# Channel factors by a mask, seven mode banks, an earlier square root and one subtract on VectorE

**Profiler page.** How to read it: one execution, slowest core, us unless ns; L and a number is a source line. 1 busy time by engine, 2 the same in 40 slices (tenths; PEclk the granted TensorE clock), 3 DMA queues, 4 the chain that set the end, 5 groups by cost and what they waited for, 6 DMA issues and landing times. The chain is left out here.

```text
span 1171.6 us, 28650 instructions
## 1 busy us (share of the span) xinstructions
PE 1053.2 (90%) x11604; PEld 954.6 (81%) x11604; DVE 948.2 (81%) x2189; ACT 623.1 (53%) x1263; POOL 319.4 (27%) x213
## 2 busy tenths in 40 slices
PE   0699989999999989999989799999998999899675
PEld 0699989999999989999977688777777777777553
DVE  8478857877688847985768688899999999999985
ACT  5323353325423353212545477767777777777665
POOL 0344013430344013440122344432332332233000
PEclk9999999999999989999999799999999999899999
DMA  9565078614774078600001500002443444441244
GB/s 388 213 235 184 1 294 336 224 48 201 299 256 146 13 295 323 229 0 1 1 1 62 227 2 1 1 1 80 134 132 124 144 145 145 145 145 73 109 179 180
DMA packets 27454, 167.43 MB, mean 143 GB/s; under 512 B 3168, under 2 KB 3296, under 8 KB 11872
## 3 DMA queue, kind: packets, MB, share of 16 engines
q1 hardware_dynamic: 23904, 141.04, 33.2%
q10 hardware_dynamic: 3456, 25.17, 5.2%
HBM read 107.47 MB, written 58.72 MB: 142 GB/s over the span
## 5 line engine op out<-in xcount | busy, mean ns | idle before, releaser
L387 PE MATMUL ps<-Whi,conv_mem 128*128 128x128 f16 x2048 | 345.2, 220 | 8.0 <-POOL conv_mem L816 8.0
L388 PE MATMUL ps<-Wlo,conv_mem 128*128 128x128 f16 x2048 | 345.2, 220 | 0.0
L389 PE MATMUL ps<-Whi,conv_mem 128*128 128x128 f16 x2048 | 345.1, 220 | 0.0
L836 POOL TENSOR_TENSOR conv_mem<-x,conv_mem 128x512 f16<-128x512 f32 x128 | 148.6, 1161 | 311.6 <-ACT conv_mem L732 311.6
L387 PEld LDWEIGHTS ps<-Whi,conv_mem 128*128 128x128 f16 x2048 | 201.2, 98 | 8.6 <-POOL conv_mem L816 5.7
L388 PEld LDWEIGHTS ps<-Wlo,conv_mem 128*128 128x128 f16 x2048 | 201.2, 98 | 0.0
L389 PEld LDWEIGHTS ps<-Whi,conv_mem 128*128 128x128 f16 x2048 | 201.2, 98 | 0.0
L816 POOL TENSOR_TENSOR conv_mem<-conv_mem 128x1161 f16<-128x1161 f32 x32 | 74.3, 2322 | 252.8 <-ACT conv_mem L645 252.8
L533 PE MATMUL ps<-cst,work 128*128 128x256 f32 x512 | 137.8, 393 | 0.0
L545 PE MATMUL ps<-boxm,conv_mem 128*128 128x256 f16 x1024 | 133.2, 273 | 0.0
L952 DVE SCALAR_TENSOR_TENSOR x<-ps,small,x 128x1024 f32<-128x1024 f32 x64 | 82.2, 1284 | 57.1 <-PE ps L389 56.8
(11 more groups left out here) (215 smaller groups left out, 1925.2 us busy)
## 6 DMA issues: line engine op xcount, KB each, us to landing
x<-x_pairs SPq DMA_DIRECT2D x32, 1024.0 KB, 6.5
out<-x SPq DMA_DIRECT2D x32, 1024.0 KB, 5.2
x_dram<-x ACTq DMA_DIRECT2D x24, 1024.0 KB, 7.0
x<-x_dram SPq DMA_DIRECT2D x24, 1024.0 KB, 6.5
conv_mem<-x_blocks SPq DMA_DIRECT2D x32, 580.5 KB, 3.8
work<-x_blocks SPq DMA_DIRECT2D x32, 580.5 KB, 3.8
x<-coeff SPq DMA_DIRECT2D x8, 1024.0 KB, 6.1
cst<-const SPq DMA_DIRECT2D x1, 1290.0 KB, 21.9
```

The source lines that it names most:

```text
L387: mm(o, xh, Whi[:, d, :], start=d == 0, stop=False)
L388: mm(o, xh, Wlo[:, d, :], start=False, stop=False)
L389: last = mm(o, xl, Whi[:, d, :], start=False, stop=d == 3)
L836: gp.tensor_tensor(xlo[n % 4].rearrange("p r w -> p (r w)"), X[1 - n // C % 2][:, n % C, :, :].rearrange("p r w -> p (r w)"), xhi[n % 4].r ...
```

**Starting point.**

| what | value |
|---|---|
| time, median of 3 | 1171.81 us (1171.61 to 1172.1) |
| profiled execution: own time, span | 1173.42 us, 1171.6 us |
| mean granted TensorE clock | 0.979 |
| busy PE, DVE, ACT, POOL | 1053.2, 948.2, 623.1, 319.4 us |
| first conv matmul; images change at | 42.2 us; 174, 304, 436 us |
| end of the four images' stages | about 563 us |
| VectorE subtract of 128x512 to f16 (L1143) | 683 ns mean |
| mode matmul (L445), median | 275 ns |

**Computes.**

```python
x = x + conv3x3(gn(x), weight) + bias
x = x + irfft2(modes32x32(rfft2(gn(x))) * Wc)     # Wc = proj @ coeff, complex, mixes the channels
x = x + box_filter_17x17(gn(x))
x = x + wavelet_pyramid_3_levels(gn(x))

def gn(v, G=16, eps=1e-05):
    g = v.reshape(B, G, C // G, H, W)
    return ((g - mean(g)) / sqrt(var(g) + eps)).reshape(v.shape)
```

**Change tried.** The products that turned the factors into columns are gone. VectorE multiplies the factors of all 16 groups, which each partition holds, by the constant mask `gsel` (one where the group is that of the partition's channel), and sums them. The mask is loaded with the first constants. The mode groups use banks 0 to 6 in turn and then bank 4, and the waits that guard the banks are changed to fit. ScalarE makes the square root of the next image after row group 13 instead of 15, and its second high part after mode group 1 instead of 3; VectorE scales the second chunk after the first low part instead of the third. TensorE waits for the last row group's copy ahead of the third mode matmul instead of the first. ScalarE takes one square root of a constant at its start. The low part of the very first chunk is made by VectorE.

```diff
--- before.py
+++ after.py
@@ -159,7 +159,7 @@
         energy = parts[:, 0:64].rearrange("p (j e) -> p j e", j=8)
         energies = sb("energies", [P, 16])
         pcol = [sb(f"pcol{n}", [P, 4]) for n in range(2)]
-        rows = sb("rows", [1, 2, 4, C])
+        picked = sb("picked", [P, 2, G])
         work = sb("work", [P, 9216])
 
         raw = [a[:, CB * KP * e:CB * KP * (e + 1)].rearrange("p (w k) -> p w k", w=CB)
@@ -219,7 +219,7 @@
         norms = [norm2[:, :, :], of_bst1[:, 576:672].rearrange("p (n g) -> p n g", n=6)]
 
         ps = ctx.enter_context(nc.psum_tensor("ps", [P, 8, 512], F32))
-        ps_mean, ps_var, ps_col = ps[:, 7, 0:G], ps[:, 7, G:2 * G], ps[:, 7, 2 * G:2 * G + 2]
+        ps_mean, ps_var = ps[:, 7, 0:G], ps[:, 7, G:2 * G]
         x1_dram = nc.dram_tensor("x1_dram", (B - 1, K, C, 2, W), F32).ap()
 
         names = ("param_in const_in box_in proj_in setup_dve setup_pe bound_ready bound_done prod_done prod_high prod_low chain achain "
@@ -239,7 +239,7 @@
         stored = [sem(f"stored{k}") for k in range(B)]
 
         def sums_of(layer, i):
-            return {0: 6 * i, 1: 6 * i + 3, 3: 24 + i}[layer]
+            return {0: 4 * i, 1: 4 * i + 2, 3: 4 * B + i}[layer]
 
         def stds_of(layer, i):
             return {0: 2 * i + 1, 1: 2 * i + 2, 3: 8 + i + 1}[layer]
@@ -278,7 +278,7 @@
         PLACE = (0, 2, 1, 3)
 
 
-        MODE_BANK = (4, 5, 6, 2, 3, 4, 5, 6)
+        MODE_BANK = (0, 1, 2, 3, 4, 5, 6, 4)
 
         block = ctx.enter_context(nc.Block())
 
@@ -299,7 +299,7 @@
                 sp.dma_start(channels(0, g), x_pairs[0, :, 4 * g:4 * g + 4]).then_inc(x_in[0][g], 16)
             sp.dma_start(wraw, conv_w).then_inc(S["param_in"], 16)
             sp.dma_start(bias[:, :], conv_b).then_inc(S["param_in"], 16)
-            first = CONST["ident"][0]
+            first = CONST["gsel"][0]
             sp.dma_start(cst[:, first:], const[:, first:]).then_inc(S["param_in"], 16)
             for g in range(4, 8):
                 sp.dma_start(channels(0, g), x_pairs[0, :, 4 * g:4 * g + 4]).then_inc(x_in[0][g], 16)
@@ -362,16 +362,8 @@
                 pe.wait_ge(S["sums_ready"], sums_of(layer, i) + 2)
                 mm(ps_var, c("var"), st[:, 1, 0:G], start=True, stop=True).then_inc(S["sums_done"], 1)
 
-            def columns(layer, i):
-                pe.wait_ge(S["sums_ready"], sums_of(layer, i) + 3)
-                for a in range(2):
-                    last = mm(ps_col[:, a:a + 1], rows[0:1, a, :, :].rearrange("p a c -> p (a c)"), c("one")[0:1, 0:1],
-                              start=True, stop=True)
-                last.then_inc(S["sums_done"], 1)
-
             mean(0, 0)
             variance(0, 0)
-            columns(0, 0)
             for b in range(B):
                 h = b % 2
 
@@ -392,9 +384,10 @@
                 if b == 0:
                     conv(0, 0, True)
                 else:
+
+                    pe.wait_ge(S["xm_low"], b * 8 - 6)
                     conv(0, 0, False)
-
-                    pe.wait_ge(S["xm_low"], b * 8 - 3)
+                    pe.wait_ge(S["xm_low"], b * 8 - 4)
                 conv(1, 1, b == 0)
                 with pe.Fori(1, NCH // 2) as t:
                     for e in range(2):
@@ -419,15 +412,11 @@
                         mean(1, b)
                     elif n == 5:
                         variance(1, b)
-                    elif n == 9:
-                        columns(1, b)
                     if b + 1 < B:
                         if n == 12:
                             mean(0, b + 1)
-                        elif n == 14:
+                        elif n == 13:
                             variance(0, b + 1)
-                        elif n == 15:
-                            columns(0, b + 1)
                     if b == B - 1:
                         if n == 13:
                             pe.wait_ge(S["bound_ready"], 1)
@@ -436,12 +425,13 @@
                         elif n == 15:
                             pe.wait_ge(S["bound_ready"], 2)
                             mm(ps[:, 7, 384:385], c("one")[0:1, :], small[0:1, 21:22], start=True, stop=True).then_inc(S["bound_done"], 1)
-                pe.wait_ge(S["a_ready"], b * 16 + 16)
                 for ig in range(8):
-                    if ig >= 5:
-                        pe.wait_ge(S["xm_low"], b * 8 + ig - 4)
+                    if ig == 7:
+                        pe.wait_ge(S["xm_low"], b * 8 + 5)
                     for n in range(4):
                         wh, a = n // 2, n % 2
+                        if ig == 0 and n == 2:
+                            pe.wait_ge(S["a_ready"], b * 16 + 16)
                         last = mm(ps[:, MODE_BANK[ig], 0:128],
                                   A[:, wh, M * a + 4 * ig:M * a + 4 * ig + 4, :].rearrange("p i c -> p (i c)"),
                                   dw[:, wh, a, :], start=n == 0, stop=n == 3)
@@ -453,8 +443,8 @@
             for m in range(16):
                 if m % 2 == 0:
                     pe.wait_ge(x_in[0][m // 2], 16 + x_count(2))
-                if m == 1:
-                    pe.wait_ge(S["xm_low"], 29)
+                if m < 2:
+                    pe.wait_ge(S["xm_low"], 26 + 2 * m)
                 elif m == 2:
                     pe.wait_ge(S["xm_low"], 32)
                 if m >= 3:
@@ -628,6 +618,8 @@
             ident = ACT.Identity
             act.wait_ge(S["param_in"], 48)
 
+            act.activation(small[:, 13:14], c("one")[:, 0:1], ACT.Sqrt)
+
             def add_bias(b, ch):
                 act.wait_ge(S["counted"], b * C + ch + 1)
                 x = X[b % 2][:, ch, :, :]
@@ -671,8 +663,9 @@
                         add_bias(b + 1, n + 9)
                     elif more and 5 <= n < 15:
                         add_bias(b + 1, n + 7)
-                    if more and n == 15:
+                    if more and n == 13:
                         std(0, b + 1)
+                    elif more and n == 15:
                         conv_high(b + 1, 0)
                 for ig in range(8):
                     act.wait_ge(S["modes_done"], b * 8 + ig + 1)
@@ -680,7 +673,7 @@
                         act.wait_ge(S["dc_fixed"], b + 1)
                     act.activation(XM[:, 0, ig, :, b, :], ps[:, MODE_BANK[ig], 0:128].rearrange("p (m s) -> p m s", s=8), ACT.Copy,
                                    scale=pcol[1][:, 2:3]).then_inc(S["xm_high"], 1)
-                    if more and ig == 3:
+                    if more and ig == 1:
                         conv_high(b + 1, 1)
                 if more:
                     for ch in range(22, C):
@@ -811,6 +804,11 @@
             for b in range(B):
                 for q in range(NCH):
                     e = q % 2
+                    if b == 0 and q == 0:
+
+                        continue
+                    if b == 0 and q == 1:
+                        pool.wait_ge(S["lo_ready"], 1)
                     pool.wait_ge(S["hi_ready"], b * NCH + q + 1)
                     flat = [a.rearrange("p w k -> p (w k)") for a in (lo[e], raw[q % 4], hi[e])]
                     gp.tensor_tensor(flat[0], flat[1], flat[2], ALU.subtract).then_inc(S["lo_ready"], 1)
@@ -877,20 +875,20 @@
                 link(v.tensor_tensor(st[:, 7, 0:G], st[:, 7, 0:G], st[:, 5, 0:G], ALU.mult))
                 link(v.tensor_scalar(st[:, 7, 0:G], st[:, 7, 0:G], -0.5, 1.5, ALU.mult, ALU.add))
                 link(v.tensor_tensor(norm[:, 0, :], st[:, 6, 0:G], st[:, 7, 0:G], ALU.mult))
-                link(v.scalar_tensor_tensor(norm[:, 1, :], st[:, 4, 0:G], -1.0, norm[:, 0, :], ALU.mult, ALU.mult))
-                for a, src in enumerate((norm[0:1, 0, :], norm[0:1, 1, :] if layer == 0 else st[0:1, 4, 0:G])):
-                    for r4 in range(4):
-                        last = v.tensor_copy(rows[0:1, a, r4, :].rearrange("p (g c) -> p g c", c=2), src.unsqueeze(2).to_broadcast([1, G, 2]))
-                last.then_inc(S["sums_ready"], 1)
-                if meantime:
-                    meantime()
-                dve.wait_ge(S["sums_done"], n + 3)
-                link(v.tensor_copy(pcol[layer][:, 0:2], ps_col))
+                if layer == 0:
+                    link(v.scalar_tensor_tensor(norm[:, 1, :], st[:, 4, 0:G], -1.0, norm[:, 0, :], ALU.mult, ALU.mult))
+                else:
+                    link(v.tensor_copy(norm[:, 1, :], st[:, 4, 0:G]))
+
+                link(v.tensor_tensor(picked[:, :, :], norm[:, :, :], c("gsel").unsqueeze(1).to_broadcast([P, 2, G]), ALU.mult))
+                link(v.tensor_reduce(pcol[layer][:, 0:2], picked[:, :, :], AX.X, ALU.add))
                 v.tensor_scalar(pcol[layer][:, 2:3], pcol[layer][:, 0:1], XS if layer == 0 else MS, None, ALU.mult)
                 if layer == 1:
                     for a, src in enumerate((norm[:, 0, :], st[:, 4, 0:G], st[:, 5, 0:G])):
                         v.tensor_copy(kept[:, a, PLACE[i], :], src)
```

(10 more changed lines are left out.)

**Effect.** Run time went down by 1.4%.

The changed kernel takes 1155.4 us (median, 1153.81 to 1156.21) against 1171.71 us (1171.43 to 1172.1) before: ratio 0.9859, 95% interval 0.9842 to 0.9876, 16.3 us less. The forecast was 1155 us. The profiled execution has a span of 1154.1 us, 17.5 us less than the one before; that one was itself 1.7 us above its median.

The account below looks back on a forecast made before the run. TensorE was taken as the limit through the four conv stages, stopping only where an image begins, for the channel factors; 3.5 (start) + 12.5 (changes of image) + 0.6 (last image) = 16.6 us gave 1155 us, between 1148.5 and 1161.

Parts of the forecast that it names:

- The start: Ahead of the first conv: earlier square root, shorter way of the factors and first low part on VectorE save 3.5 us.
- The forecast's middle term: Ahead of the first conv: masked product and sum, about 0.45 us each, replace copies-to-read of 1.9 us; 1.5 go.
- The changes of image: At three changes of image: earlier factors and dropped column products save 4 us each, 12.5 with a little clock in the third.
- The collision: At changes of image: second scaling starts while GpSimd subtracts, where such a scaling took 3.06 us instead of 0.9.
- the forecast without a collision: Whole kernel, had the second scaling not run into GpSimd's subtract: 1150 us.
- banks and a lower clock: At changes of image: 64 mode matmuls took 9.04 us but need 7.1; the rest was put down to these two.
- The last image: In the last image, which has no change of image behind it: 0.6 us saved.
- The rival that ScalarE and VectorE would hold back the first conv chunks by 5 us: Each image's first conv chunks: 5 us later behind high parts, scalings and mode copies, four times, 1175 us; slower 0.02.

**Why the prediction was right.**

It forecast 1155 us (1148.5 to 1161); the kernel took 1155.4 us against 1171.71.

**The main cause.** TensorE is the limit through the conv, row and mode stages, and its one long stop in them was where an image begins, 3.09 us for the channel factors of the next image (it also waits 0.40 us for the variance in a row stage and 0.78 us ahead of the third conv chunk, before as after). The factors now arrive sooner, for two reasons: the square root is taken two row groups earlier, and the factors reach the partitions by a mask and a sum on VectorE. With the square root alone put back the kernel took 1166.0 us, 10.6 more, and an image from row stage to row stage again took as long as in the kernel before (130.7, 130.5, 132.0 us against 130.5, 130.5, 132.5; in the changed kernel 126.4, 126.4, 127.0). With the factors through TensorE again it took 1163.3 us, 7.9 more. Up to the coefficient products, where the touched part ends, the traces of these two are 13.9 and 9.9 us behind the changed kernel's, together more than the 18.4 us that the whole change saves there: they can't be added, since either one alone also brings back lost clock. The third part, the start, is read from the traces: the first conv matmul begins 3.47 us sooner. The earlier place of the second high part was not undone by itself, so its share is not shown.

**The start, forecast 3.5 us, measured 3.47.** Before, the load of the square root's table ran from 31.62 to 32.90 us, and the first operation behind the square root began at 33.22; now it begins at 32.42: 0.8 us. From the first copy of the factors to their first use as columns lay 34.76 to 36.82, 2.06 us; now 33.97 to 34.41, 0.44 us: 1.6 us. From the first high part's start to the first matmul went 3.69 us, now 2.63: 1.06 us. The forecast's middle term, 1.5 us, was right for a wrong reason: with 0.45 us for each of the two new operations, as it says, only 1.0 of the 1.9 us would go. They took 0.19 and 0.18 us, 0.44 together from start to use. The Trainium skill, page "ScalarE: Activation LUTs", section "What ACT_TABLE_LOAD costs", gives about 1283 ns for such a load, and the trace agrees with 1.28 us. Its section "Table sets: the hidden batching unit" says that cheap functions such as copy and identity are in every set; the trace agrees here, since after a square root as ScalarE's first operation no load shows ahead of the bias additions, the later square root or the high parts.

**The changes of image, forecast 4 us each, measured 4.1, 4.1 and 5.6.** The path forecast was: square root 3 us sooner, factors 4 us sooner, then some of it lost because VectorE's second scaling would run into GpSimd's subtract, and 0.6 us for the column products dropped within the row stage. Counted from the mean's product early in the same row stage, the square root came 3.9 us sooner (20.51 instead of 24.42) and the first use of the factors 5.1 us (22.79 instead of 27.90); 0.5 us of each is the product dropped within the row stage, so both steps were a little larger than forecast. The collision came too: the scaling took 2.55 us, ending 0.6 us after GpSimd's 2.40 us subtract, and TensorE idled 1.37 us ahead of the eighth mode group. With that scaling put ahead of the subtract it took 0.88 us, the idle time was gone, and the kernel took 1149.1 us, where the forecast without a collision was 1150. The size of the collision was taken from a scaling of 3.06 us, a little too high. The Trainium skill, page "SBUF — State Buffer", section "Who interferes with whom", says that VectorE and GpSimd share one port pair as an exclusive lock, and that the order of issue decides who is blocked. For the scaling issued second the traces agree: begun 0.5 us into the subtract it took 2.55 us, begun 2.0 us into it, in the kernel before, 0.97 us, and both ended 0.6 us after the subtract. The other order was not seen: put ahead, the scaling ended 0.38 us before the subtract began.

From the end of the last row group to the first conv matmul of the next image TensorE spent 12.5 us before and 9.1 now. Its idle time there fell from 3.09 to 1.63 us (0.26 ahead of the first group's third matmul, 1.37 ahead of the eighth group), 0.5 us of column products are gone, and the other 1.4 are the mode matmuls at full clock.

**A step that missed, inside a right sum.** The prediction gave the 1.9 us by which 9.04 us of modes exceeded 7.1 to "banks and a lower clock". The banks had almost no share. The granted clock in the first eight microseconds of those modes was 0.70 and 0.87, by an estimate 1.7 us. In its last image the kernel before ran the same 64 matmuls on the same five banks at 1.00 in 7.41 us, 1.6 less than 9.04. And with the five old banks put back into the changed kernel it took 1153.3 us, no slower than with seven, and an image was 0.5 us shorter. With the 3.09 us of idle time gone the clock stayed at 1.00, which repaid the 1.7 us; with the square root alone put back TensorE idled 4.55 us, and the clock behind it was 0.50. The new bank order has a price of its own: the eighth group shares bank 4 with the fifth, and so waits for the fifth low part, where before it waited for the third. With the old banks in the changed kernel the wait ahead of it was 0.30 us instead of 1.37, and the wait ahead of the first group 0.71 instead of 0.26.

**Terms that were mis-sized.** The third change of image gave 5.6 us, not a little over 4: its modes had run at 0.50 and 0.77, 2.9 us of clock in place of the 1.7 at the first, and all of that came back. The last image gave 1.2 us instead of 0.6: besides the column product, a wait of 0.38 us for the last row group's copy ahead of its modes is gone. Against these 1.8 us more stand 0.9 us less in the untouched part behind the coefficient products (610.3 us against 609.4; with one part of the change undone it took 607.7 to 608.1, so it varies by more than that from execution to execution) and 1.2 us by which the two profiled executions lie further apart than the medians. So the agreement to half a microsecond is partly luck; the path and the three large terms are not.

The rival that ScalarE and VectorE would hold back the first conv chunks by 5 us did not come true: between the last mode matmul and the third conv chunk TensorE waits 0.78 us in both kernels.

**What to carry to other kernels.**

Where the limiting engine stops only for one small chain, count back along that chain and see how early its first link can go: here undoing the move of one square root by two row groups cost more than undoing any other part that was tried. More buffers help only if a buffer was what was waited for; check which semaphore ends the wait before giving them, and check also which earlier item the reused buffer belongs to. Give VectorE its scalings before GpSimd starts on a long operation, not during it.

**What the runs showed of the hardware.**

The clock of TensorE turned a wait into more than its length, but not always. Idle times of 1.37 us left it at 1.00. Behind 2.40 us, with the factors through TensorE again, it stayed at 1.00 at the first change of image and was 0.80 and 0.77 in the two stretches of 4 us around the gap and behind it at the second, with the eight matmuls behind the gap at 1.16 and 2.08 us; at the third they took 2.08 us again. Behind 3.09 us, in the kernel before, it was 0.70 and 0.87 at one change of image and 0.50 and 0.77 at another. Behind 4.55 us, with the square root put back, it was 0.50. The same kernel and the same gap can thus cost 0 or about 1 us more, and by this much the gain of closing a gap is uncertain.
